# Four slots to a loop round, four row buffers, and scatters behind the query block copies

## The chip, the cores and the metric

The kernel runs on one core of a Trainium2 chip, in one launch. The metric is the device time of that launch in microseconds. The engines are called PE (matmuls and transposes), PEld (its weight loads), DVE (vector), ACT (activation), POOL (GpSimd) and SP (a queue that only issues DMAs here). They run side by side and are ordered by semaphores alone.

## What is computed

One layer of cross attention and a mixture of experts, in float32, over 64 sequences of 128 tokens with 128 features:

```python
x = x + xattn(layernorm(x), ctx, ctx, mask, ...)   # 16 heads of 8, keys and values from ctx (64 x 120 x 128)
x = x + ffn(layernorm(x), Wr, W1, b1, W2, b2)      # 8 experts, hidden 512, the best 2 of each token
# ffn: probs = softmax(x @ Wr.T); topv, topi = top_k(probs, 2)
#      out = sum over the two experts e of topv[e] * (gelu(x @ W1[e] + b1[e]) @ W2[e] + b2[e])
```

## The kernel before, in words

**Stages.** The attention works on chunks of two sequences, 32 chunks (NCH). A chunk passes through a pipeline of slots: in slot s the five engines work on chunk s+3 (norm), s+2 (transposes), s+1 (projections, scores by query, row maxima), s (scores by key, exponentials, values), s-1 (second norm, router logits) and s-2 (top two, place of each token). Each engine has its own body for a slot, and `slots` (L236 to L244) runs it: slots -2 to 3 written out, slots 4 to 27 in a loop of twelve rounds of two slots, slots 28 to 33 written out. Then 39 tiles of 512 routed tokens go through the experts (`tiles`, L246 to L254: tiles -1 to 3 written out, 4 to 35 in sixteen rounds of two, 36 to 39 written out), and a last stage adds both expert outputs to each token.

**Counting.** `At` (L29 to L45) is the slot number as pair and parity; `count` and `uses` turn it into semaphore values, in registers where the slot is in a loop. Buffers that are used in turns exist twice and are chosen by parity.

**Query blocks.** For chunk s+1, DVE writes the dense queries qs and keys ks (L601). SP copies them by four DMAs each into the block tensors kb and qb (L347, semaphores kblk and qblk). PE computes scores by query (L1138), DVE takes the row maxima (mx, L606), PE turns them (L1254), DVE writes the negated maxima in a high and a low part (negm, L782 and L784), and SP copies these two rows into qb (L353). Ahead of that SP waits for the block copies (L350), since both write qb. Then the scores by key may start (L1148, in the next slot).

**Routing.** The second norm goes into `rows` (L709), of which there are two buffers, 128 x 2 x 2 x 132. POOL copies the row for the token's second expert and writes its number (L494 to L497). DVE finds the places (L663 to L685); its last step writes `posi` at the end of slot s for chunk s-2. POOL then scatters the chunk's rows to DRAM, `xd`, in four indirect DMAs (L504, semaphores scat), as the last work of its slot. `rows` and `posi` of a chunk may be written again when the scatters of the chunk two before have landed (L684, L707).

**POOL's order in a slot** is: add of the output bias for chunk s+2 (L470), split of xcT into high and low parts (L478, L480), in slots 0, 1 and 28 to 33 the split of one expert's weights (L486, L488; SP stores them by L358 and then loads the next by L317 and L318), row copy of chunk s-1, scatters of chunk s-2. DVE does the normalisation of the heads first in its slot (L566, L570), and PE turns the result (L1126) ahead of the first scores by key.

Of the kernel before, what the change touches and what calls it, by code (L numbers as in the profile page):

```python
# [23 lines left out]
P = 128  # L24
# [4 lines left out]
class At:  # L29


    def __init__(self, pair, parity):
        self.pair, self.parity = pair, parity

    def __add__(self, k):
        n = self.parity + k
        return At(self.pair + n // 2 if n // 2 else self.pair, n % 2)

    def count(self, each, more=0):

        return self.pair * (2 * each) + (self.parity * each + more)

    def uses(self, each, more=0):

        return self.pair * each + (each + more)  # L45


def moe_attention(nc, x, ctx, mask, Wq, bq, Wk, bk, Wv, bv, Wo, bo, Wr, W1, b1, W2, b2, out):
# [23 lines left out]
    with ExitStack() as st:  # L72
        sb = lambda name, shape, dt=F32: st.enter_context(nc.sbuf_tensor(name, shape, dt))
        sem = lambda name: st.enter_context(nc.semaphore(name))
        two = lambda name: [sem(f"{name}{k}") for k in range(2)]

# [5 lines left out]
        rows = [sb(f"rows{k}", [P, 2, 2, ROW]) for k in range(2)]  # L82
# [66 lines left out]
        posi = [sb(f"posi{k}", [P, 4], I32) for k in range(2)]  # L149
# [71 lines left out]
        scat, rows2, ids_done = two("scat"), sem("rows2"), sem("ids_done")  # L221
# [14 lines left out]
        def slots(eng, body):  # L236

            for s in range(-2, 4):
                body(At(s // 2, s % 2), s)
            with eng.Fori(2, NCH // 2 - 2) as pair:  # L240
                body(At(pair, 0), None)
                body(At(pair, 1), None)
            for s in range(NCH - 4, NCH + 2):
                body(At(s // 2, s % 2), s)  # L244

        def tiles(eng, body):  # L246

            for t in range(-1, 4):
                body(At(t // 2, t % 2), t)
            with eng.Fori(2, NT // 2 - 1) as pair:  # L250
                body(At(pair, 0), None)
                body(At(pair, 1), None)
            for t in range(2 * (NT // 2 - 1), NT + 1):
                body(At(t // 2, t % 2), t)  # L254
# [26 lines left out]
        def _(sp):  # L281
# [30 lines left out]
            def slot(s, n):  # L312
# [23 lines left out]
                if exists(n, 1):  # L336
# [13 lines left out]
                    sp.wait_ge(qblk[c.parity], c.uses(64))  # L350
# [15 lines left out]
            for k in range(2):  # L366
                sp.wait_ge(scat[k], 64 * (NCH // 2))
# [62 lines left out]
        def _(pool):  # L430
# [21 lines left out]
            for k in range(2):  # L452
                g.memset(rows[k][:, :, :, D:ROW], 0.0).then_inc(kept, 1)
# [5 lines left out]
            pool.wait_ge(kept, 9)  # L459

            def slot(s, n):
# [19 lines left out]
                if n in WSLOTS:  # L481
                    e = WSLOTS[n]
                    pool.wait_ge(wraw_in, 32 * (e + 1))
                    if e >= 1:
                        pool.wait_ge(wsave, 16 * e)
                    g.tensor_scalar(wsp[:, 0], hid[:], 1.0, 0.0, ALU.mult, ALU.add).then_inc(wsplit, 1)  # L486
                    pool.wait_ge(wsplit, 2 * e + 1)
                    g.tensor_tensor(wsp[:, 1], hid[:], wsp[:, 0], ALU.subtract).then_inc(wsplit, 1)  # L488
                if exists(n, -1):
# [3 lines left out]
                    rw = rows[r.parity]  # L493
# [5 lines left out]
                if exists(n, -2):  # L499

                    r = s + -2
                    alone(pool, pos_done, r.count(1, 1))
                    for bk in range(4):
                        g.indirect_dma_start(xd, bass.IndirectOffsetOnAxis(ap=posi[r.parity][:, bk:bk + 1], axis=0),  # L504
                                             rows[r.parity][:, bk // 2, bk % 2, :], None,
                                             bounds_check=SPARE - 1, oob_is_err=False).then_inc(scat[r.parity], 16)
# [35 lines left out]
        def _(dve):  # L542
# [39 lines left out]
            def slot(s, n):  # L582
# [49 lines left out]
                def route(k):  # L632
# [18 lines left out]
                    elif k == 4:  # L651
                        dve.wait_ge(top_chain, r.count(6, 4))
                        v.tensor_tensor(rows[r.parity][:, :, :, D + 1], tope[:, :, 0:2],
# [9 lines left out]
                def position(k):  # L663
# [14 lines left out]
                    elif k == 2:  # L678
                        dve.wait_ge(pos_chain, r.count(3, 2))
                        v.tensor_reduce(posf[:, :], placed[:], op=ALU.add, axis=AX.X).then_inc(pos_chain, 1)  # L680
                    else:
                        dve.wait_ge(pos_chain, r.count(3, 3))
                        if exists(n, -4):
                            dve.wait_ge(scat[r.parity], r.uses(64, -64))  # L684
                        v.tensor_copy(posi[r.parity][:, :], posf[:, :]).then_inc(pos_done, 1)  # L685
# [13 lines left out]
                def norm_x1():  # L699

                    if exists(n, -1):
# [4 lines left out]
                        if exists(n, -3):  # L706
                            dve.wait_ge(scat[m.parity], m.uses(64, -64))  # L707
                        for b in range(2):
                            last = v.tensor_scalar(rows[m.parity][:, b:b + 1, 0, 0:D], xres[:, bass.ds(m.count(2, b), 1), :],  # L709
# [68 lines left out]
                if exists(n, 1):  # L778
# [3 lines left out]
                    v.tensor_scalar(negm[k][:, 0, :], nsrc, -1.0, None, ALU.mult).then_inc(nm_split, 1)  # L782
                    dve.wait_ge(nm_split, c.count(2, 1))
# [26 lines left out]
            slot(At(-2, 1), -3)  # L810
# [52 lines left out]
            dve.wait_ge(kept, 9)  # L863
# [76 lines left out]
        def _(act):  # L940
# [83 lines left out]
            def take_on(s, k):  # L1024
                act.wait_ge(ont_full, s.count(2, k + 1))
                if isinstance(s.pair, int) and s.count(2, k) == 0:
                    pass
                else:
                    act.wait_ge(wo_full, s.count(2, k))
# [37 lines left out]
        def _(pe):  # L1067
# [94 lines left out]
            def slot(s, n):  # L1162
# [20 lines left out]
                for t in range(8):  # L1183
# [53 lines left out]
                    if exists(n, -1) and t == 6:  # L1237
# [3 lines left out]
                        for b in range(2):  # L1241
                            last = t_.transpose(small[0][:, b * S:(b + 1) * S], rows[1 - s.parity][:, b, 0, 0:D], ident[:, :])
# [108 lines left out]
```

## Time and profile before

| | us |
|---|---|
| median of three runs | 1069.22 (1068.82 to 1069.47) |
| the profiled execution | 1072.87 |
| its span, first to last instruction | 1071.1 |
| PE, PEld busy | 830.9, 584.5 |
| DVE busy | 778.1 |
| ACT busy | 539.8 |
| POOL busy | 485.6 |

The busy times are sums over stages with different limits. The attention's loop lasts from about 138 to 588 us of the span, the tables of the routing are ready at about 692, and the experts start at about 707. The granted clock of TensorE was 0.922 of full speed over the whole span, 1.00 in the loop and 0.50 from 660 to 700 us.

### The profile page before, as it was taken

What the parts mean: (1) busy time and instruction counts of PE and PEld (TensorE: products, weight loads), DVE (VectorE), ACT (ScalarE), POOL (GpSimd) and SP (SyncE); (2) the same over time, 40 slices, a digit from 0 to 9 for tenths busy, and PEclk for the clock granted to TensorE, in tenths of its full rate; (3) what the DMA queues carried; (4) which work ended last, traced back from release to release, by engine and by line L of the source; (5) the groups of instructions that cost most, each with busy time, mean ns of one, the idle gap of its engine ahead of it and who ended that gap; (6) DMA issues with size and microseconds to landing.
All of it is one profiled execution on the core that took longest, in us unless ns stands there. A gap on an engine that the chain in (4) does not pass through costs nothing.

```text
span 1071.1 us, 23998 instructions
## 1 busy us (share of the span) xinstructions
PE 830.9 (78%) x5926; PEld 584.5 (55%) x5926; DVE 778.1 (73%) x2536; ACT 539.8 (50%) x1001; POOL 485.6 (45%) x705
## 2 busy tenths in 40 slices
PE   0587989898988989898998878149888888888700
PEld 0455666565656666565656654037666676767500
DVE  8865888888888888888888776626565656555525
ACT  1143555455555545455555443037677676777500
POOL 6222335343433435343343553704656676666620
PEclk9878999999999999999999896569999999999955
DMA  1234324233332423333232454466666666656359
GB/s 46 53 104 125 97 63 105 70 98 78 85 92 72 103 62 98 77 95 82 76 100 73 135 144 130 136 202 199 202 192 213 192 210 199 215 178 201 113 160 311
DMA packets 154718, 138.82 MB, mean 130 GB/s; under 512 B 25742, under 2 KB 122363, under 8 KB 153660
## 3 DMA queue, kind: packets, MB, share of 16 engines
q1 hardware_dynamic: 137148, 117.15, 38.6%
q0 software_dynamic: 9088, 17.07, 4.6%
q10 hardware_dynamic: 8448, 4.20, 1.3%
q8 instruction: 14, 0.23, 0.1%
q14 instruction: 20, 0.16, 0.0%
HBM read 72.61 MB, written 33.92 MB: 99 GB/s over the span
## 4 chain that ended last, share of the span: by engine, by line
PE 36%; DVE 22%; issue 14%; DMA 12%; SPq 7%; POOL 5%; ACT 3%; DVEq 1%; POOLq 1%; ACTq 0%
DVE mx L606 6%; DMA b2tile<-bsb 5%; PE bank L1148 5%; POOL yd L536 4%; PE bank L1158 4%; PE bank L1138 3%; DVE vyy L623 3%; PE bank L1098 3%; PE bank L1121 2%; PE bank L1100 2%; PE bank L1099 2%; DMA wsp<-yd 2%; DMA kb<-ks 2%; DMA qb<-negm 2%; DVE rows L709 1%
## 5 line engine op out<-in xcount | busy, mean ns | idle before, releaser
L536 POOL DMA_INDIRECT yd<-vs,idn x156 | 162.9, 1044 | 108.1 <-DVE vs L914 70.5
L504 POOL DMA_INDIRECT xd<-rows,posi x128 | 126.2, 986 | 159.6 <-DVE posi L685 124.0
L969 ACT ACTIVATE pt<-bank 120x512 f32<-120x512 f32 x256 | 145.6, 596 | 104.8 <-PE bank L1148 104.1
L894 DVE TENSOR_TENSOR qb<-hid,qb 128x512 fp32r<-128x512 f32 x156 | 108.1, 693 | 114.6 <-ACT hid L1054 114.3
L606 DVE TENSOR_REDUCE mx<-bank 128x4 f32<-128x480 f32 x256 | 160.9, 649 | 12.5 <-PE bank L1138 12.5
L1051 ACT ACTIVATE qb<-bank,b1tile 128x512 fp32r<-128x512 f32 x156 | 107.7, 690 | 78.3 <-PE bank L1313 72.1
L1138 PE MATMUL bank<-kb,qs 128*128 128x480 f32 x256 | 103.6, 449 | 47.3 <-DVE mx L606 35.3
L1148 PE MATMUL bank<-qb,ks 128*120 128x512 f32 x256 | 123.0, 501 | 6.4 <-DMA qb<-negm 6.2
L1158 PE MATMUL bank<-pt,vs 120*32 120x128 f32 x2048 | 113.8, 296 | 3.3 <-ACT pt L969 1.4
L1054 ACT ACTIVATE hid<-bank,b1tile 128x512 f32<-128x512 f32 x156 | 106.5, 683 | 0.0
L1138 PEld LDWEIGHTS bank<-kb,qs 128*128 128x128 f32 x256 | 48.2, 198 | 89.0 <-DVE mx L606 68.1
L1296 PE MATMUL bank<-qb,kb 128*128 128x512 f32 x156 | 71.3, 457 | 31.7 <-DMA b2tile<-bsb 29.1
L494 POOL TENSOR_SCALAR rows<-rows 128x256 f32<-128x256 f32 x32 | 13.1, 411 | 141.9 <-DVE rows L709 141.9
L962 ACT ACTIVATE part<-bank,rowselq 128x512 fp32r<-128x512 f32 x64 | 44.1, 688 | 62.7 <-PE bank L1104 62.0
L1148 PEld LDWEIGHTS bank<-qb,ks 128*120 128x120 f32 x256 | 45.3, 187 | 52.7 <-issue 33.2
L601 DVE TENSOR_TENSOR qs<-bank,part 128x512 fp32r<-128x512 f32 x64 | 44.3, 692 | 35.6 <-ACT part L962 33.5
L1158 PEld LDWEIGHTS bank<-pt,vs 120*32 120x32 f32 x2048 | 41.3, 110 | 51.3 <-issue 21.9
L962 ACT ACTIVATE part<-bank,rowselk 128x480 fp32r<-128x480 f32 x64 | 42.4, 662 | 46.6 <-PE bank L1102 45.7
L1311 PE MATMUL bank<-kb 128*128 128x512 f32 x156 | 62.7, 402 | 2.1 <-DMA b1tile<-bsb 1.7
L1313 PE MATMUL bank<-kb 128*128 128x512 f32 x156 | 62.7, 402 | 0.0
L1312 PE MATMUL bank<-kb 128*128 128x512 f32 x156 | 61.8, 396 | 0.0
L1299 PE MATMUL bank<-qb,kb 128*128 128x512 f32 x156 | 61.7, 395 | 0.0
(192 smaller groups left out, 2047.2 us busy)
## 6 DMA issues: line engine op xcount, KB each, us to landing
kb<-wd SPq DMA_DIRECT2D x78, 512.0 KB
qb<-qs SPq DMA_DIRECT2D x128, 128.0 KB, 2.4
kb<-ks SPq DMA_DIRECT2D x128, 120.0 KB
rows<-xd SPq DMA_DIRECT2D x39, 264.0 KB, 2.7
wd<-wsp SPq DMA_DIRECT2D x8, 1024.0 KB, 4.9
xres<-in_x SPq DMA_DIRECT2D x32, 128.0 KB, 2.1
hid<-in_L_ffn_W SPq DMA_DIRECT2D x16, 256.0 KB
pt<-yd SPq DMA_DIRECT2D x16, 256.0 KB, 5.5
```

What stands on the lines that cost most here:

```text
L504: g.indirect_dma_start(xd, bass.IndirectOffsetOnAxis(ap=posi[r.parity][:, bk:bk + 1], axis=0), rows[r.parity][:, bk // 2, bk % 2, :], None ...
L536: g.indirect_dma_start(yd, bass.IndirectOffsetOnAxis(ap=idn[k][:, j:j + 1], axis=0), yrow[k][:, j, :], None, bounds_check=2 * NTOK - 1, oo ...
L606: v.tensor_reduce(mx[:, b, gg, :], wide[(4 + u) % 3][:, 0:J * KL].rearrange("p (j k) -> p j k", j=J), op=ALU.max, axis=AX.X).then_inc(w_fr ...
L894: v.tensor_tensor(hhl[:, 1, c, :], hid[:, c % 2, :], hhl[:, 0, c, :], ALU.subtract).then_inc(h_lo, 1)
L962: a.activation(dst, src, ACT.Identity, scale=rowsel[1 - u // 2][:, 0:1]).then_inc(w_part, 1)
L969: a.activation(pt[t % NP][:].rearrange("p j q -> p (j q)"), scores[t % 2][0:KL, :], ACT.Exp, scale=SCALE).then_inc(exp_done, 1)
L1051: a.activation(hhl[:, 0, c, :], bank[c][:, :], ACT.Gelu, bias=bias).then_inc(h_hi, 1)
L1054: a.activation(hid[:, c % 2, :], bank[c][:, :], ACT.Gelu, bias=bias).then_inc(h_val, 1)
L1138: t_.matmul(wide[(4 + u) % 3][:, 0:J * KL].rearrange("p (j k) -> p j k", j=J), qs[c.parity][:, b, g, :], kb[c.parity][:, g, :, b * KL:(b + ...
L1148: t_.matmul(scores[t % 2][0:KL, :].rearrange("p (j q) -> p j q", j=J), ks[s.parity][:, g, b * KL:(b + 1) * KL], qb[s.parity][:, b, g, :, : ...
L1158: last = t_.matmul(heads[R * j:R * j + R, g * S:(g + 1) * S], vs[s.parity][:, b, G * g + j, :], pt[t % NP][:, j, :], start=True, stop=True ...
L1296: t_.matmul(y[:, :], w[:, 0, 1, cs], hhl[:, 0, c, :], start=c == 0, stop=False)
```

## The change

Rounds of the two loops hold four slots, or four tiles. They cover the same slots (4 to 27, six rounds) and tiles (4 to 35, eight rounds) as before, and the same ones are written out. `At` counts in quads and phases; `count` and `uses` give the same values as before, and `turns` counts the uses of a buffer that exists four times. `rows`, `posi` and `scat` exist four times, and DVE's two waits for landed scatters look four chunks back.

POOL scatters chunk s-3 in slot s, behind the splits and ahead of the row copy, and waits first until the block copies of chunk s+1 have landed. In the last slots the chunks left over follow without that wait. SP no longer waits for these copies ahead of negm's; DVE does, between the two steps of negm.

```diff
 class At:
-    def __init__(self, pair, parity):
-        self.pair, self.parity = pair, parity
+    def __init__(self, quad, phase):
+        self.quad, self.phase, self.parity = quad, phase, phase % 2
...
     def count(self, each, more=0):
-        return self.pair * (2 * each) + (self.parity * each + more)
+        return self.quad * (4 * each) + (self.phase * each + more)
     def uses(self, each, more=0):
-        return self.pair * each + (each + more)
+        return self.quad * (2 * each) + (self.phase // 2 * each + each + more)
+    def turns(self, each, more=0):
+        return self.quad * each + (each + more)
...
         def slots(eng, body):
             for s in range(-2, 4):
-                body(At(s // 2, s % 2), s)
-            with eng.Fori(2, NCH // 2 - 2) as pair:
-                body(At(pair, 0), None)
-                body(At(pair, 1), None)
+                body(At(s // 4, s % 4), s)
+            with eng.Fori(1, NCH // 4 - 1) as quad:
+                for phase in range(4):
+                    body(At(quad, phase), None)
...
                     sp.wait_ge(nm_split, c.count(2, 2))
-                    sp.wait_ge(qblk[c.parity], c.uses(64))
                     for half in range(2):
...
+            def scatter(r):
+                alone(pool, pos_done, r.count(1, 1))
+                for bk in range(4):
+                    g.indirect_dma_start(xd, bass.IndirectOffsetOnAxis(ap=posi[r.phase][:, bk:bk + 1], axis=0),
+                                         rows[r.phase][:, bk // 2, bk % 2, :], None,
+                                         bounds_check=SPARE - 1, oob_is_err=False).then_inc(scat[r.phase], 16)
...
+                if exists(n, -3) and (n is None or n <= NCH):
+                    if exists(n, 1):
+                        alone(pool, qblk[1 - s.parity], (s + 1).uses(64))
+                    scatter(s + -3)
                 if exists(n, -1):
                     r = s + -1
...
-                if exists(n, -2):
-                    r = s + -2
-                    alone(pool, pos_done, r.count(1, 1))
-                    for bk in range(4):
-                        g.indirect_dma_start(...)
+                if n is not None and n >= NCH:
+                    scatter(s + -2)
...
                     v.tensor_scalar(negm[k][:, 0, :], nsrc, -1.0, None, ALU.mult).then_inc(nm_split, 1)
+                    dve.wait_ge(qblk[k], c.uses(64))
                     dve.wait_ge(nm_split, c.count(2, 1))
```

## Rows read from the trace of the kernel before

**Rows 1.** The page: the span, and the chain's shares by engine.

```profile
span 1071.1 us, 23998 instructions
...
PE 36%; DVE 22%; issue 14%; DMA 12%; SPq 7%; POOL 5%; ACT 3%; DVEq 1%; POOLq 1%; ACTq 0%
```

**Rows 2.** Windows: busy us and instructions of PE, PEld, DVE, ACT, POOL; clock; DMA share, GB/s.

```profile
309.17:346.41 37.24, 33.69 (x293) 22.69 (x293) 32.53 (x133) 19.82 (x41) 15.02 (x23) 1.00 0.33 85
...
652.70:692.50 39.80, 18.72 (x116) 10.47 (x116) 28.19 (x115) 7.63 (x16) 24.00 (x25) 0.50 0.44 140
```

**Rows 3.** The chain of waits in one loop slot: start us, us, what.

```profile
306.28 0.04 SPq L350
...
306.98 2.15 DMA qb<-negm
```

**Rows 4.** SP's timeline in a loop slot (start, us, what), and L347's landings.

```profile
333.94 2.57 SPq L347 DMA_DIRECT2D qb<-qs  x4
...
DMA to landing us min/median/max: 2.3/2.4/3.8
```

**Rows 5.** DVE's timeline in the same stretch.

```profile
326.72 0.26 DVE L566 RECIPROCAL rden<-bank 128x16 f32<-128x16 f32 x1 [0.29 <-PE bank L1121]
...
340.22 0.59 DVE L709 TENSOR_SCALAR rows<-xres,mv,y 128x128 f32 x2
...
342.88 0.28 DVE L782 TENSOR_SCALAR negm<-bank 32x128 fp32r<-32x128 f32 x1
```

**Rows 6.** Branches of the slots loop, L240: ns min/median/max, first and last start.

```profile
L240 PEldq COMPARE_BRANCH  x12: 76/208/231, 175.5 to 585.0; - x12
...
L240 DVEq COMPARE_BRANCH  x12: 50/56/67, 177.0 to 586.5; - x12
```

**Rows 7.** POOL's timeline in the same stretch.

```profile
327.31 1.03 POOL L504 DMA_INDIRECT xd<-rows,posi  x1 [4.17 <-DVE posi L685]
...
331.19 0.97 POOL L504 DMA_INDIRECT xd<-rows,posi  x1 [0.30 <-issue]
...
335.11 1.28 POOL L480 TENSOR_TENSOR xcTl<-xcT,xcTh 128x512 fp32r<-128x512 f32 x1 [0.16 <-POOL xcTh L478]
340.97 0.41 POOL L494 TENSOR_SCALAR rows<-rows 128x256 f32<-128x256 f32 x1 [4.58 <-DVE rows L709]
```

**Rows 8.** A scatter beside DVE: POOL's timeline, DVE's, and all of L616.

```profile
655.20 0.97 POOL L504 DMA_INDIRECT xd<-rows,posi  x1 [2.22 <-issue]
...
655.51 0.17 DVE L755 TENSOR_SCALAR ve<-mv 128x4 f32<-128x4 f32 x1
655.72 0.46 DVE L616 TENSOR_SCALAR nve<-ve 128x4 f32<-128x4 f32 x1
...
L616 DVE TENSOR_SCALAR nve<-ve x36: 158/158/457, 16.8 to 672.0; 128x4 f32<-128x4 f32 x36
```

**Rows 9.** DMA queues: the page's instruction queues; then all queues, 170 to 588 us.

```profile
q8 instruction: 14, 0.23, 0.1%
q14 instruction: 20, 0.16, 0.0%
...
q1 hardware_dynamic: 50646, 28.84, 27.8%
q0 software_dynamic: 2816, 5.95, 4.4%
```

**Rows 10.** The end: chain in slot 30; POOL's, DVE's and SP's timelines after it.

```profile
635.15 5.10 DMA kb<-ks
...
674.15 1.07 POOL L486 TENSOR_SCALAR wsp<-hid 128x1024 fp32r<-128x1024 f32 x1
...
673.58 1.66 DVE L626 SCALAR_TENSOR_TENSOR y<-vyy,y 128x4 f32<-128x4 f32 x1
...
675.47 2.19 DVE L623 TENSOR_TENSOR vyy<-yy,nve 128x4 f32<-128x4 f32 x1
...
662.27 0.35 SPq L358 DMA_DIRECT2D wd<-wsp  x1
```

More of the change, by code:

```diff
@@ L75, in moe_attention @@
         two = lambda name: [sem(f"{name}{k}") for k in range(2)]
+        four = lambda name: [sem(f"{name}{k}") for k in range(4)]
         xres = sb("xres", [P, B, D])
@@ L81, in moe_attention @@
         xn = [sb(f"xn{k}", [P, 2, D]) for k in range(2)]
-        rows = [sb(f"rows{k}", [P, 2, 2, ROW]) for k in range(2)]
+        rows = [sb(f"rows{k}", [P, 2, 2, ROW]) for k in range(4)]
         xcT = [sb(f"xcT{k}", [P, N2 + KW]) for k in range(2)]
@@ L148, in moe_attention @@
         posf = sb("posf", [P, 4])
-        posi = [sb(f"posi{k}", [P, 4], I32) for k in range(2)]
+        posi = [sb(f"posi{k}", [P, 4], I32) for k in range(4)]
         idf = sb("idf", [P, 4])
@@ L365, in _ @@
                 sp.dma_start(xd[bass.ds(row, TB), :].rearrange("(p n) w -> p n w", p=P), zrows[:, :, :]).then_inc(tail_done, 16)
-            for k in range(2):
-                sp.wait_ge(scat[k], 64 * (NCH // 2))
+            for k in range(4):
+                sp.wait_ge(scat[k], 64 * (NCH // 4))
             sp.wait_ge(wsave, 16 * E)
@@ L451, in _ @@
             g.memset(zrows[:, :, D:D + 1].bitcast(I32), NOWHERE).then_inc(zrow_done, 1)
-            for k in range(2):
+            for k in range(4):
                 g.memset(rows[k][:, :, :, D:ROW], 0.0).then_inc(kept, 1)
@@ L705, in norm_x1 @@
                             dve.wait_ge(x2t_full, s.count(1, -1))
[L706 to L707 removed]
+                        if exists(n, -5):
+                            dve.wait_ge(scat[m.phase], m.turns(64, -64))
                         for b in range(2):
[L709 removed]
+                            last = v.tensor_scalar(rows[m.phase][:, b:b + 1, 0, 0:D], xres[:, bass.ds(m.count(2, b), 1), :],
                                                    mv[:, 2 + b, 0:1], ys[1][:, 2 + b:3 + b], ALU.subtract, ALU.mult)
@@ L1025, in take_on @@
                 act.wait_ge(ont_full, s.count(2, k + 1))
-                if isinstance(s.pair, int) and s.count(2, k) == 0:
+                if isinstance(s.quad, int) and s.count(2, k) == 0:
                     pass
@@ L1241, in slot @@
                         for b in range(2):
-                            last = t_.transpose(small[0][:, b * S:(b + 1) * S], rows[1 - s.parity][:, b, 0, 0:D], ident[:, :])
+                            last = t_.transpose(small[0][:, b * S:(b + 1) * S], rows[(s + -1).phase][:, b, 0, 0:D], ident[:, :])
                         last.then_inc(x2t_full, 1)
```

39 lines of the change are left out of this document (18 added, 21 removed).

## The prediction

> **What bounds the kernel now.** I read the page first: the span, and the shares of the chain by engine [rows 1]. No engine has even half of it, so the chain changes hands all the time; the limit has to be read stage by stage. The stretches of the windows view come next [rows 2]: in the loop over slots two slots take 37.24 us with DVE busy 32.5 and PE 33.7 us; the last stretch before the experts, 652.7 to 692.5, has PE busy only 18.7 of 39.8 us, and DVE 28.2. The DMA engines are a third full in the loop.
>
> The chain of waits of one slot [rows 3] shows the handover that sets the period: the row maxima on DVE, then negm, then two small DMAs on SP's queue, 2.15 us in flight, then the first by-key matmul. The reader should see that the scatters to xd are not on it, nor the query block copies. The block copies of this slot are issued from 333.94 on [rows 4]; the fourth starts about 0.6 before the end of that row and lands 2.4 later, so at 333.94 + 2.57 - 0.6 + 2.4 = 338.3, five microseconds before the next negm at 342.88 [rows 5]. So two of the three things that the change touches lie beside the path in the loop, and what it can win or lose there is indirect: the ports that POOL and DVE share, the sequencers, and the size of the loop.
>
> **The change part by part.** (1) The wait for the block copies leaves SP and goes to DVE, between the two negm steps. On SP one step of 0.04 us and 0.04 of issue lie on the chain [rows 3]: -0.08 us in each slot where the landing comes last. On DVE it stands behind a wait of 5 us ago, and ahead of one that waits for the first negm step in any case; cover: that step's 0.28 us. Behind it on DVE are only the second negm step and the router. If the cover is too short it costs the same 0.08. Half as many branches: PE's branch takes 0.21 us, DVE's 0.06 [rows 6]; PE's lies ahead of the projections of every second slot, and six of twelve go. Together between -1.9 (24 x 0.08) and 0; I take -1.0, as a branch not taken wins only what the DMA landing leaves open.
>
> (2) The scatters. In slot s POOL now scatters chunk s-3 behind the split of xcT and ahead of the row copy, and waits for the block copies of s+1. Today the first starts at 327.31 and the fourth ends at 331.19 + 0.97, 4.85 us later [rows 7]. After the change POOL is free at 335.11 + 1.28 = 336.39 [rows 7], waits until 338.3, and the first scatter starts some 1.0 later (today it stands 0.9 behind the end of posi; one more register wait is added), 339.3, the last ends at 344.2. Queued behind them: the row copy (340.97 now, then about 344.3), and the add of bob of the next slot, which needs xn, ready at about 345. Nobody waits for the copied rows but POOL's own next scatter two slots later, and the third and fourth buffer give that room; the split that ACT and PE wait for comes 10 us after. So nothing queued on POOL gets onto the path. What moves is what DVE meets. Under today's scatters DVE does work off the path. Under the new ones it does the maxima and the norm of L709, two steps, 0.59 us together, from SBUF to SBUF [rows 5], on the path. The nearest row for that pair is L616, the same kind of instruction on 4 columns: normally 0.158, but 0.457 when it starts 0.52 us into a scatter, and its end is that scatter's end, 656.17 [rows 8]. So the second half of a scatter, some 0.45 of each 1.27 us, holds such a step up. Bounds: 0, if L709 falls into first halves, and 0.45 for each slot if it always starts at the worst point. In this slot the held stretch is 339.8 to 340.3 and L709 starts at 340.22; I take 0.1 us x 24 slots = +2.4, with +10.8 as the other end. The steps that read PSUM, the maxima above all, show no such thing, and the split of xcT, which holds DVE up too, doesn't move.
>
> (3) The loop of four slots. In the loop today no instruction is fetched: from 170 to 588 us the DMA view has the two data queues alone, while the page counts 14 fetches on q8 and 20 on q14 in all [rows 9]. q8 is TensorE's with 16 KB each (0.23 MB in 14), q14 the others' with 8 KB. The built program of before has 253 instructions in DVE's loop, 64 bytes each, 16.2 KB. Starting where it does, it lies in three pieces of 8 KB, and the piece behind it had been fetched too: four pieces held, and the branch back finds its piece. With four slots it has about 490 instructions (twice 253, some register sums less, a wait for each slot more), 31 KB in five pieces. No row shows DVE holding five. TensorE holds its loop of 662 instructions, 42 KB, and doubles it also. Bounds for DVE's branch back: nothing if the pieces are held, and from 2.15 us (negm's DMA, the nearest small transfer [rows 3]) to 4 us if it has to fetch. I take 2.1: DVE's branch is at about 177.0 + 4 x 37.2 = 325.9 [rows 2, 6], so its next step, L566, starts at 328.0, not at 326.72 [rows 5]; its idle time before it is within that. PE waits for it with the transpose that stands before the first by-key matmul, so some 1.4 us (328.1 with the wake-up, less 326.7) go onto the path, for 5 branches back: +7.0. If it is held: 0. That is the largest and least certain term. I take it because the four pieces are the most that DVE is seen to hold, and a piece more is fetched ahead each time.
>
> The Trainium skill (Runtime: NRT & Kernel Launch, section on instruction fetch mechanics) says that every engine but TensorE has 32 KiB of instruction memory, TensorE 128, in two lines of 16 KiB, and that a taken branch to a page outside it waits for a fetch. The trace agrees on fetches ahead, but its 8 KB pieces and TensorE's 42 KB loop without a fetch speak against two lines only. By 32 and 128 KiB in total the sum would be the one that I take; by two lines TensorE would fetch too.
>
> (4) The end. In the slots from 28 on, POOL also splits the expert weights, today behind the scatters. The split then stands in DVE's way: 1.66 us in L626 at 673.58 and 2.19 in L623 at 675.47 [rows 10], 3.5 us of pure waiting (two steps of 0.16 off). The split of 674.15 had been free to start once its weights were there, about 7 us after the write at 662.27 [rows 10], so near 669. After the change no scatter stands ahead of it: it meets other DVE work, of which I take 1.0 us as lost, and the split of the slot before starts about 1.0 earlier, an estimate by the same count. That is -2.5 - 1.0. In slot 30 the key block copies take 5.10 us to land, on the chain, with a scatter beside them [rows 10]; the scatter's own share of the DMA engines is 4.4% of 418 us over 22 scattered chunks [rows 9], 0.8 us each: -0.8. Sum -4.3, between -6 and 0.
>
> (5) The experts. Their loop covers the same tiles 4 to 35 in eight rounds instead of sixteen; branches and register sums fall away where SP and POOL set the pace in part: -1.0, between -3 and +3, since that stage repeats no tile exactly. Two more memsets of 0.16 us on POOL at the start are behind memsets that DVE already waits out: 0.
>
> Sum: -1.0 + 2.4 + 7.0 - 4.3 - 1.0 = +3.1. The profiled execution took 1072.87 us (span 1071.1), 3.65 over the median of the runs, 1069.22; its durations give differences, which I put on the median: **1072.3 us**.
>
> **The rivals.** (A) DVE holds the larger loop, so term 3 falls away. For it: TensorE's 42 KB loop. Against: four pieces of 8 KB are all that DVE is seen with. It gives -3.9: **1065.3 us**, faster. It turns on how much is held: from a fifth piece up.
>
> (B) Scatter and DVE exclude each other for all of a scatter, not its second half. The Trainium skill (SBUF — State Buffer, the text on the shared pair) says the pair of ports is held for the whole instruction, against DVE steps in a two-port mode. As a mechanism here: L709's two steps would meet a scatter in almost every slot and wait up to 0.5 us more; with the routing steps behind it, 0.45 x 24 = +10.8 where I have +2.4. Against it: L755 ended normally inside the first half of a scatter, at 655.51 it took 0.17 us, and only L616 behind it was held [rows 8]. It gives **1080.7 us**. TensorE fetching at its branch too costs about the same (5 x 1.5 more) and counts here.
>
> (C) The scatters' traffic does delay transfers of the path today. Price 0.8 us a slot, 24 slots, -19: **1053 us**. Against it: in the loop the chain passes through the negm copy alone, and the key copies are ready before PE asks.
>
> (D) The new wait doesn't wait, because the copies land before POOL gets there: 336.39 against 338.3 says it waits 1.9 us; without it the scatters start at 337.4 and the held stretches fall on other steps, same time within 2 us. It changes no chance.
>
> **How the numbers follow.** Forecast 0.50, A 0.35, B 0.10, C 0.05. A measurement of this kernel tells about 0.2% from no change, 2.1 us. Forecast, own range 1066 to 1078: a tenth of it is faster, a third same, the rest slower. A: two thirds faster, the rest same. Faster 0.05 + 0.23 + 0.05 = 0.33, slower 0.28 + 0.10, and a little of A, 0.40, same 0.27. The range 1062 to 1080 leaves out C, half of B and the far end of A.
>
> **What would show each step.** In the profile after: fetches on q14 in the middle of the slots loop, and L566 late in every fourth slot by over 1 us (term 3; none of both says A); L709's two steps longer than 0.59 us in most slots (term 2); the period of the other slots at 18.6 us; L626 and L623 near 0.16 in the last slots, and the span from 588 to the tables shorter by about 4 us (term 4). The forecast is wrong if the loop's period changes in every slot, or if the experts' stage moves by more than 3 us.

## The result, and the profile after

| | before | after |
|---|---|---|
| median | 1069.85 us (10 runs, 1067.31 to 1074.69) | 1084.86 us (10 runs, 1080.60 to 1088.52) |
| ratio, 95% interval | | 1.0132 (1.0109 to 1.0155) |
| profiled execution | 1072.87 | 1090.24 |
| its span | 1071.1 | 1087.8 |

The kernel became 15 us slower: 1.3%. The prediction was 1072.3 with a range up to 1080, so the sign of its sum held and the size did not. The line numbers of after are others: its slots loop is L245, L566 is now L576, L709 is L719, L504 is L469, and L1098, L1126 and L1148 (first key projection, the transpose after L570, scores by key) are L1109, L1137 and L1159.

The page of after (queues: packets, MB, share), which answers to [rows 1, 9]:

```profile
span 1087.8 us, 23595 instructions
...
q14 instruction: 55, 0.45, 0.1%
q8 instruction: 17, 0.28, 0.1%
...
PE 32%; DVE 23%; issue 16%; DMA 13%; SPq 7%; POOL 5%; ACT 2%; DVEq 1%; POOLq 1%; ACTq 0%
```

q14 has 55 fetches of code where before had 20. The chain's shares by engine differ from [rows 1] by 4 points at most (PE 32% for 36%, issue 16% for 14%): where the loss lies can't be read from them. The DMA view of after from 170 to 588 us shows where the fetches lie, where before had none [rows 9]:

```profile
q1 hardware_dynamic: 49048, 27.98, 28.9%
q0 software_dynamic: 2816, 5.95, 4.3%
q14 instruction: 33, 0.27, 0.2%
q8 instruction: 3, 0.05, 0.1%
```

**Where the time went** can be read off one row, the branches of the slots loop (ns min/median/max, first and last start):

```profile
L245 PEldq COMPARE_BRANCH  x6: 83/215/234, 212.0 to 599.5; - x6
...
L245 DVEq COMPARE_BRANCH  x6: 55/63/63, 213.6 to 601.1; - x6
```

DVE's last branch is 387.5 us behind its first, five rounds of four slots: 77.5 us a round. Before, eleven rounds of two took 409.5 us [rows 6], so 74.45 us for four slots. That is 3.05 us a round, 15.2 us in five. Of the 16.7 us between the two spans the rest is +2.1 behind the last branch (1087.8 - 601.1 against 1071.1 - 586.5) and -0.6 ahead of the loop.

**One branch back**, DVE's timeline (start, us, what; in brackets its idle time before):

```profile
290.83 0.66 DVE L705 TENSOR_SCALAR xn<-xres,mv,y 128x128 f32 x2
291.41 0.15 DVE L695 CAST posi<-posf 128x4 int32<-128x4 f32 x1
294.29 0.26 DVE L576 RECIPROCAL rden<-bank 128x16 f32<-128x16 f32 x1 [2.72 <-issue]
294.58 0.29 DVE L580 TENSOR_TENSOR on<-bank,rden 128x128 f32<-128x128 f32 x1
```

In undisturbed slots L576 starts 0.1 us (after, 272.91 to 273.00) to 0.45 us (before, L566 [rows 5]) behind the step of posi; here it is 2.9. Here DVE is idle for 2.72 us, and `<-issue` says that nothing which the profile shows held it, no semaphore either. The chain of waits in the same place, and PE's timeline:

```profile
291.03 0.06 DVEq L245
...
291.49 0.08 DVE posi L695
291.57 2.37 issue
293.94 0.05 DVEq L245
...
294.29 0.27 DVE rden L576
...
295.32 0.40 PE bank L1159
...
297.84 0.21 PE bank L1109
```

```profile
292.32 0.28 PE L1113 MATMUL bank<-augx,augk 128*128 128x256 f32 x1
295.02 0.30 PE L1137 MATMUL bank<-ident,on 128*128 128x128 f32 x1 [2.41 <-DVE on L580]
```

The branch is taken at 291.03. The next instruction of DVE's sequencer comes at 293.94, 2.9 us later. The DMA view of just these 2.9 us has one packet of code:

```profile
q14 instruction: 1, 0.01, 0.9%
```

In the trace it starts 1.1 us behind the branch and takes 0.44 us; DVE goes on 1.4 us behind its end. The next packet starts 0.7 us after that and holds nothing up. It is the same at each of the five branches back: the packet that DVE is waiting for starts 1.1 us behind the branch. PE waits 2.41 us for DVE with L1137, ahead of the first scores by key. The windows of after (busy us and instructions of PE, PEld, DVE, ACT, POOL; clock; DMA share, GB/s) show what PE does next:

```profile
293.90:296.20 2.30, 1.18 (x5) 0.72 (x5) 1.88 (x8) 0.66 (x2) 0.00 (x0) 0.97 0.22 61
296.20:299.50 3.30, 3.12 (x22) 2.33 (x21) 1.93 (x15) 0.71 (x2) 0.00 (x0) 0.50 0.51 113
299.50:309.50 10.00, 8.98 (x80) 5.47 (x79) 7.95 (x27) 5.99 (x11) 2.97 (x4) 1.00 0.30 65
```

Behind its idle stretch TensorE runs for some 3 us at a granted clock of 0.50, its lower level of 1.2 GHz, with 3.12 of 3.30 us busy; then it is at 1.00 again. That happens behind four of the five branches. Behind the fourth, taken at 446.78, TensorE waits as long (2.37 us) and the clock stays up:

```profile
446.78:465.57 18.79, 14.96 (x135) 9.73 (x133) 13.94 (x54) 9.49 (x20) 5.57 (x10) 1.00 0.33 79
```

The chain has L1109's matmuls at 0.21 us in the slow stretch, where they are 0.12 apart at full clock. Measured between the first scores by key of neighbouring slots, the slot that holds the branch back takes 21.0 us where a slot of before takes 18.6 (+2.4), the slot behind it 19.4 to 19.9 where the clock fell and 18.5 where it didn't, 19.4 in the mean (+0.8), the other two 18.4 and 18.6 (-0.2). The sum is +3.0, the 3.05 of the branch rows.

**The other steps.** L719's two steps, which the moved scatters were to hold up, and POOL's timeline in an undisturbed slot:

```profile
L719 DVE TENSOR_SCALAR rows<-xres,mv,y x64: 330/339/499, 95.8 to 692.8; 128x128 f32 x48, 128x128 f32<-128x128 f32 x16
```

```profile
322.15 1.28 POOL L492 TENSOR_TENSOR xcTl<-xcT,xcTh 128x512 fp32r<-128x512 f32 x1 [0.16 <-POOL xcTh L490]
326.48 1.03 POOL L469 DMA_INDIRECT xd<-rows,posi  x1 [3.05 <-DMA qb<-qs]
```

The median of L719 is 339 ns, against 337 for L709 in before; the longest is 499, against 347. The first scatter starts at 326.48, behind 3.05 us of idle time that ends on the block copies; the prediction had 2.9 (336.39 to 339.3). The last slots, DVE's timeline and the chain, which answer to [rows 10]:

```profile
676.54 2.23 DVE L636 SCALAR_TENSOR_TENSOR y<-vyy,y 128x4 f32<-128x4 f32 x1
...
687.04 1.66 DVE L663 TENSOR_TENSOR rows<-tope,tinv 128x4 f32<-128x4 f32 x1
```

```profile
651.64 5.16 DMA kb<-ks
```

The expert weights' split still holds a step of DVE for 2.23 and another for 1.66 us. It meets other lines than before, no fewer. The key block copy still takes 5.16 us. The windows of slots 28 to 31, from there to the tables, and of tiles 0 to 37:

```profile
602.72:669.31 66.59, 54.99 (x419) 36.77 (x419) 49.85 (x190) 28.59 (x59) 29.31 (x34) 0.84 0.44 120
669.31:707.17 37.86, 18.65 (x116) 10.48 (x116) 26.58 (x114) 7.51 (x16) 25.01 (x25) 0.50 0.44 143
733.61:1024.48 290.87, 255.68 (x1209) 197.75 (x1210) 174.84 (x263) 210.66 (x341) 185.46 (x287) 0.99 0.64 198
```

104.45 us for the first two together; in before the same two stretches (588.21 to 692.30) take 104.09. The tiles take 290.87, in before (717.03 to 1007.87) 290.84.

### The profile page after: what moved, and what is told of

Same layout as the page of the kernel before. It is cut to its first block, busy times and chain, and to the rows that moved or that the text cites. A ratio compares the mean times of both kernels' runs of the same rounds, so it can differ in the third digit from the quotient of the medians.

```text
span 1087.8 us, 23595 instructions
## 1 busy us (share of the span) xinstructions
PE 836.9 (77%) x5926; PEld 589.9 (54%) x5926; DVE 769.0 (71%) x2536; ACT 540.0 (50%) x1001; POOL 487.3 (45%) x707
## 4 chain that ended last, share of the span: by engine, by line
PE 32%; DVE 23%; issue 16%; DMA 13%; SPq 7%; POOL 5%; ACT 2%; DVEq 1%; POOLq 1%; ACTq 0%
DVE mx L616 6%; DMA b2tile<-bsb 6%; PE bank L1159 5%; POOL yd L546 4%; PE bank L1169 4%; PE bank L1149 3%; DMA qb<-negm 3%; DMA wsp<-yd 2%; DVE vyy L633 2%; PE bank L1109 2%; PE bank L1132 2%; PE bank L1111 2%; PE bank L1110 2%; DMA kb<-ks 2%; DVE rows L719 1%
## 5 line engine op out<-in xcount | busy, mean ns | idle before, releaser
L469 POOL DMA_INDIRECT xd<-rows,posi x128 | 127.0, 992 | 111.4 <-DMA qb<-qs 56.8
L616 DVE TENSOR_REDUCE mx<-bank 128x4 f32<-128x480 f32 x256 | 160.8, 648 | 8.9 <-PE bank L1149 8.5
L1159 PE MATMUL bank<-qb,ks 128*120 128x512 f32 x256 | 124.7, 508 | 6.0 <-DMA qb<-negm 4.9
L490 POOL TENSOR_SCALAR xcTh<-xcT 128x512 fp32r<-128x512 f32 x32 | 20.5, 639 | 214.7 <-ACT xcT L1014 214.7
L1307 PE MATMUL bank<-qb,kb 128*128 128x512 f32 x156 | 71.3, 457 | 32.2 <-DMA b2tile<-bsb 30.6
L1159 PEld LDWEIGHTS bank<-qb,ks 128*120 128x120 f32 x256 | 46.0, 190 | 52.3 <-issue 32.5
L1322 PE MATMUL bank<-kb 128*128 128x512 f32 x156 | 62.3, 399 | 1.5 <-DMA b1tile<-bsb 1.5
L1324 PE MATMUL bank<-kb 128*128 128x512 f32 x156 | 62.1, 398 | 0.0
L1310 PE MATMUL bank<-qb,kb 128*128 128x512 f32 x156 | 61.8, 396 | 0.0
L1308 PE MATMUL bank<-qb,kb 128*128 128x512 f32 x156 | 61.7, 395 | 0.0
```

What stands on the lines that cost most here:

```text
L616: v.tensor_reduce(mx[:, b, gg, :], wide[(4 + u) % 3][:, 0:J * KL].rearrange("p (j k) -> p j k", j=J), op=ALU.max, axis=AX.X).then_inc(w_fr ...
L1159: t_.matmul(scores[t % 2][0:KL, :].rearrange("p (j q) -> p j q", j=J), ks[s.parity][:, g, b * KL:(b + 1) * KL], qb[s.parity][:, b, g, :, : ...
L1307: t_.matmul(y[:, :], w[:, 0, 1, cs], hhl[:, 0, c, :], start=c == 0, stop=False)
```

## The experiments

The first theory, from the trace of after: nearly all of the loss is VectorE's code, fetched again at each branch back, and TensorE's clock behind it. Its rivals: the moved scatters, TensorE's doubled loop, or a stall of another kind. A second question is how large a round may be.

| run | what | median us | ratio to before (95%) | four slots, us |
|---|---|---|---|---|
| e1_dve_four | before, VectorE's rounds of four | 1088.92 | 1.0166 (1.0134 to 1.0199) | 78.0 |
| e2_others_four | before, the other three's rounds of four | 1071.11 | 0.9992 (0.9973 to 1.0011) | 74.3 |
| e3_old_place | after, scatters at the old place | 1085.59 | 1.0141 (1.0111 to 1.0171) | 77.6 |
| e4_back_edge_named | after, VectorE's branch told ahead | 1067.88 | 0.9976 (0.9954 to 0.9999) | 74.3 |
| e7_named_old_place | e4, scatters at the old place | 1068.73 | 0.9967 (0.9951 to 0.9983) | 74.1 |
| e8_named_at_once | e4, scatters without the new wait | 1066.66 | 0.9947 (0.9929 to 0.9965) | 74.0 |
| e5_padded_in_three | before, 14 instructions more a round | 1079.50 | 1.0077 (1.0052 to 1.0102) | 75.5 |
| e6_padded_in_four | the same, loop moved | 1075.50 | 1.0043 (1.0027 to 1.0059) | 75.4 |
| e9_more_in_three | before, 34 more a round | 1116.43 | 1.0413 (1.0375 to 1.0450) | 82.1 |
| e10_more_in_four | the same, loop moved | 1155.28 | 1.0768 (1.0730 to 1.0805) | 88.6 |
| e11_all_named_at_once | e8, three more branches told ahead | 1070.21 | 0.9991 (0.9971 to 1.0010) | 74.1 |
| e12_before_all_named | before, four branches told ahead | 1078.86 | 1.0080 (1.0050 to 1.0109) | 75.0 |

The last column is the distance of VectorE's first and last branch over the rounds between them, put on four slots; before has 74.45. The ratios are to runs of before on the same chip, whose median there was 1070.7 to 1071.6.

### Which engine's loop

```diff
         def slots(eng, body):
+            per = 4 if eng.engine.name in ("DVE",) else 2      # e1; e2: PE, Activation, Pool
...
-            with eng.Fori(2, NCH // 2 - 2) as pair:
-                body(At(pair, 0), None)
-                body(At(pair, 1), None)
+            with eng.Fori(4 // per, (NCH - 4) // per) as group:
+                for phase in range(per):
+                    body(At(group, phase, per), None)
```

`At` takes `per` as well and counts by it; that part of the edit isn't shown.

> The kernel before, in which VectorE alone goes round its slots loop once in four slots; the other engines keep rounds of two, the scatters and the row buffers are as before. Theory 1 (what the changed kernel lost is VectorE's code: at each of its five branches back the trace of the changed kernel has no VectorE instruction for 2.7 us, two packets on q14, TensorE idle for 2.4 us and then at half its clock): the loss comes with this edit alone. Per round a slot of 21.0 in place of 18.6 us and one of about 19.6 in place of 18.6, so 3.4 us, in five rounds +17: 1082 to 1088 us. Theory 2 (the loss comes from the moved scatters or from TensorE's longer loop): within 2 us of before. By the prediction's own size of the fetch (1.4 us a round) it would be +7, 1077.

> The kernel before, in which TensorE, ScalarE and GpSimd go round their slots loop once in four slots; VectorE and SyncE keep rounds of two. Theory 1: these engines find their code in place at the branch (no fetches inside the loop in the trace of the changed kernel but VectorE's), and half of TensorE's branches of 0.21 us go: 0 to -2.5 us, 1067 to 1070. Theory 2 (the longer loop of TensorE costs too): +5 or more, 1075 or above.

e1 is 1.66% slower than before, +17.3 us on the median: 1088.92, just above the 1082 to 1088 of theory 1. DVE's timeline at its branch (its L686 is the step of posi, L567 the reciprocal) shows the stall of after, with the scatters, row buffers and waits of before:

```profile
291.10 0.16 DVE L686 CAST posi<-posf 128x4 int32<-128x4 f32 x1
294.02 0.26 DVE L567 RECIPROCAL rden<-bank 128x16 f32<-128x16 f32 x1 [2.76 <-issue]
```

e2 is the same as before: TensorE's loop of 1313 instructions in place of 661, ScalarE's of 212 and GpSimd's of 118 cost nothing at their branches, and gain no more than the interval covers. So the loss is VectorE's loop alone. (SyncE's loop was lengthened in neither; it is in e4, which is no slower than before.)

e3 takes after and puts only the scatters back:

```diff
-                if exists(n, -3) and (n is None or n <= NCH):
-                    if exists(n, 1):
-                        alone(pool, qblk[1 - s.parity], (s + 1).uses(64))
-                    scatter(s + -3)
                 if exists(n, -1):
...
-                if n is not None and n >= NCH:
+                if exists(n, -2):
                     scatter(s + -2)
```

> The changed kernel with its four-slot rounds, four row buffers and VectorE's wait for the query block, but the scatters go back to the end of GpSimd's slot, for chunk s-2, without a wait for the query block. Theory 1: the fetch stall stays, so it is the slower kernel still, 1082 to 1090, within some 3 us of the changed kernel; the undisturbed pairs of slots go back from 37.0 to the 37.2 us of before (+0.2 x 12 pairs, +2.5 us), the slots 28 to 31 take 64.5 in place of 66.6 us (-2), the end is longer by 1.7. Theory 2 (the moved scatters cost the time): 1070 to 1075.

It stays as slow as after (1.0141 against 1.0132), with 33 fetches on q14 in the loop. The pairs of undisturbed slots went to 36.87 us, not back to 37.2: the 0.2 us that after wins there isn't from the scatters' place. Its stretch of slots 28 to 31 took 66.55 us like after's, not 64.5. But these stretches lie between 64.3 and 68.8 us in all the profiles, so 2 us there say nothing about the scatters.

### The branch told ahead

```diff
-            with eng.Fori(1, NCH // 4 - 1) as quad:
+            with nc.Fori(1, NCH // 4 - 1, engines=bass.OrderedEngineSet([eng.engine]),
+                         hint_back_edge=eng.engine.name == "DVE") as quad:
```

> The changed kernel, with one instruction more ahead of VectorE's slots loop that tells its sequencer ahead of time where the loop's branch goes back to. Nothing else is changed. Theory 1, if the instruction does what its name says: the 2.7 us without an instruction after each of the five branches shrink to under 0.5 us, TensorE's clock holds, and 13 to 17 us come back: 1067 to 1073; what is left over before is slots 28 to 31 and the tables. If the instruction moves the fetch only in part, in between. Theory 2 (the stall isn't the code's): no change, 1083 to 1087.

The added instruction stands first in each round rather than ahead of the loop (505 a round where after has 504). 1067.88 us, ratio 0.9976: the loss is gone. The same place on DVE in e4 (L696 is posi, L577 the reciprocal), and its q14 row from 170 to 588:

```profile
287.07 0.15 DVE L696 CAST posi<-posf 128x4 int32<-128x4 f32 x1
287.68 0.26 DVE L577 RECIPROCAL rden<-bank 128x16 f32<-128x16 f32 x1 [0.46 <-PE bank L1133]
```

```profile
q14 instruction: 29, 0.24, 0.2%
```

The code is fetched nearly as often (29 packets in place of 33, five a round in place of six), yet DVE goes on after the branch: its idle time is 0.46 us and ends on TensorE. DVE's sequencer has its next instruction 0.5 us behind the branch, and the first packet behind the branch starts at 1.15, so what DVE needed had come before; in both kernels the last packet ahead of the branch starts some 8.5 us before it. Which piece a packet holds the trace doesn't say. The packets themselves cost nothing that shows; what costs is to ask for the loop's first piece only when the branch is taken.

### How large a round may be

VectorE's body is left as before, with n waits more on a semaphore that stands already, and the loop is placed at a chosen instruction of a piece of the code (8 KB, 128 instructions, counted from 0):

```diff
-            with eng.Fori(2, NCH // 2 - 2) as pair:
-                body(At(pair, 0), None)
-                body(At(pair, 1), None)
+            vector = eng.engine.name == "DVE"
+            with nc.Fori(2, NCH // 2 - 2, engines=bass.OrderedEngineSet([eng.engine]),
+                         head_slot={eng.engine: 40} if vector else None) as pair:   # e6, e10: 108
+                for parity in range(2):
+                    body(At(pair, parity), None)
+                    if vector:
+                        for _ in range(14):                                        # e9, e10: 34
+                            eng.wait_ge(ident_done, 2)
```

> The kernel before, with 14 waits on a semaphore that stands already at the end of each of VectorE's slots (257 instructions a round become 285), and VectorE's loop placed so that its first instruction is number 40 of a piece of the code: the round ends at number 325 and lies in three pieces of 128. Both theories: no fetch inside the loop. The 28 waits lengthen VectorE's round of 37.2 us by 28 x about 50 ns = 1.4 us, most of it in its idle time: 0 to +16 us over 22 slots, taken +5, 1075.

> The same kernel as the one with the loop at number 40, the loop of two slots placed at number 108 instead: the round ends at number 393, its last 9 instructions lie in a fourth piece. Theory A (VectorE holds four pieces, and one of them is the next one, fetched ahead, so that a round may span three): each of the 11 branches back is held as in the four-slot loop, about 3.4 us each, +25 to +37 us over its twin, 1100 to 1112. Theory B (a round may span four pieces): as its twin, within 2 us.

This pair didn't ask its question: two waits in a row became one instruction, so a round had 271 and not 285, and from number 108 it ended at 379, still in three pieces. Neither fetched at its branches. Both were slower than before, e5 by 8 us where 5 was taken, e6 by 4. e6 came out 0.3% below e5, with nearly the same rounds (75.4 and 75.5); that difference lies elsewhere and isn't explained. The pair was repeated with 34 waits a slot:

> The padded pair again with 34 waits at the end of each of VectorE's slots: the trace of the first pair had 271 instructions a round, 14 more than before's 257 and not 28, so its round from number 108 ended at 379, still in three pieces of 128. 34 a slot should make 291. Here the loop begins at number 40 of a piece and ends at 331, in three pieces: no fetch in the loop by either theory; the first pair's 28 waits cost 0.2 us a slot, so these some 0.5, +11 us, 1080 to 1086.

> The same loop placed at number 108: 291 instructions end at 399, the last 15 in a fourth piece. Theory A (four pieces are held with the one fetched ahead, so a round may span three): a fetch at each of 11 branches back, 2.4 us of stall each and a slot at a lower clock behind it, +25 to +37 us over its twin, 1105 to 1122. Theory B (a round may span four pieces, and what the four-slot round of 504 lacks is a fifth): as its twin within 2 us.

e9, at number 40: the instruction queue from 170 to 588, DVE's timeline around a branch, and the branch row.

```profile
q14 instruction: 1, 0.01, 0.0%
```

```profile
363.05 0.16 DVE L690 CAST posi<-posf 128x4 int32<-128x4 f32 x1
364.61 0.26 DVE L571 RECIPROCAL rden<-bank 128x16 f32<-128x16 f32 x1 [1.40 <-issue]
```

```profile
L241 DVEq COMPARE_BRANCH  x13: 50/56/69, 137.8 to 630.5; - x13
```

Its one fetch belongs to the first round. e10, at number 108: the same, and the chain of waits at a branch.

```profile
q14 instruction: 48, 0.39, 0.3%
```

```profile
359.97 0.05 DVEq L247
360.02 0.05 issue
360.14 0.06 DVEq L241
360.20 3.04 issue
```

```profile
363.59 0.26 DVE L571 RECIPROCAL rden<-bank 128x16 f32<-128x16 f32 x1 [4.98 <-issue]
```

```profile
L241 DVEq COMPARE_BRANCH  x13: 53/63/69, 140.0 to 671.3; - x13
```

Rounds have 291 instructions in both. At number 40 nothing is fetched at a branch; at number 108, where the last 15 instructions lie in a fourth piece, 48 packets are fetched in that stretch, and behind each branch there is nothing for 2.7 to 3.6 us (3.04 in these rows). By the branch rows the loops last 492.7 and 531.3 us: 38.6 us more for 11 branches back, 3.5 us each, and the medians differ by 38.9. Theory A holds a little above its upper end. Number 108 by itself isn't the cause: e6 begins there too and fetches nothing.

The reading that fits is that VectorE holds four pieces of 128 instructions, of which one is the piece fetched ahead, so a round may touch three. In e10 a packet starts 0.4 to 0.7 us ahead of each branch back, when the round has come to its fourth piece, and another 1.0 to 1.9 us behind it, which DVE waits for: the piece ahead was a fifth, and the loop's first was gone. In e9 the piece ahead is the fourth; it is fetched once, in the first round, 8.3 us ahead of the branch, and stays. After's round of 504 touches at least four wherever it stands.

e9 itself is +46 us over before, not +11 as expected. The chain of e10 has the added waits in turns of 0.05 us L247 and 0.05 us issue, so 17 instructions a slot take 1.7 us; they stand at the end of DVE's slot, right ahead of L571, and there the slack is short. TensorE's clock adds to it. PE's timeline in e9, and the windows of two rounds:

```profile
344.14 0.30 PE L1131 MATMUL bank<-ident,on 128*128 128x128 f32 x1 [1.43 <-DVE on L575]
```

```profile
261.91:301.61 39.70, 33.39 (x292) 22.63 (x292) 31.96 (x132) 20.13 (x41) 15.02 (x23) 1.00 0.30 79
301.61:342.79 41.18, 34.88 (x292) 23.72 (x292) 31.96 (x132) 20.11 (x41) 15.01 (x23) 0.96 0.29 76
```

Behind idle stretches of only 1.3 to 1.5 us the clock falls to 0.50 for some 3 us in nearly every round of two slots. The one round between 180 and 630 that has none of it (from 261.91) takes 39.7 us, the others about 41.1. So of the 1.9 us that e9 is longer in a slot than before, by that round 1.2 come from the waits and 0.7 from the clock. That both twins have this is why only their difference is used.

### The scatters' place and the new wait, without the stall

e7 is e4 with e3's edit. e8 is e4 with the wait alone taken out:

```diff
                 if exists(n, -3) and (n is None or n <= NCH):
-                    if exists(n, 1):
-                        alone(pool, qblk[1 - s.parity], (s + 1).uses(64))
                     scatter(s + -3)
```

> The changed kernel with VectorE's branch back told ahead (as in the last run before this one), and the scatters at the end of GpSimd's slot again, for chunk s-2, without the wait for the query block: what the new place and the wait are worth, without the stall over them. From the undisturbed pairs (36.87 us with the old place, 37.01 with the new): the old place is 0.14 us a pair better, x 14 = -2 us against the same kernel with the new place, 1066. If the moved scatters keep off the query block's copies as the change means, the other way: +1 to +3, 1069 to 1071.

> The changed kernel with VectorE's branch back told ahead, and the scatters at the start of the slot but without GpSimd's wait for the query block's copies. Theory: GpSimd's 4 us of wait a slot end, the scatters go 3 to 4 us sooner and lie beside the copies of the key and the query block; these land in 2.4 and 2.1 us where the path doesn't hang on them, so the time is within 2 us of the same kernel with the wait, 1066 to 1070. If the wait protects the copies as the change means: their landing grows toward 5 us and the time by 0.5 to 1 us a slot, 1082 or more.

The group of scatters on the page of after, then on that of e8 (busy, mean ns | idle before, what ended it), and how the copies into qb, negm's among them, land in e8 (min/median/max):

```profile
L469 POOL DMA_INDIRECT xd<-rows,posi x128 | 127.0, 992 | 111.4 <-DMA qb<-qs 56.8
```

```profile
L470 POOL DMA_INDIRECT xd<-rows,posi x128 | 126.7, 990 | 36.5 <-issue 33.6
```

```profile
DMA to landing us min/median/max: 2.1/2.1/3.1
```

The wait of 56.8 us for the block copies is gone, the copies still land in 2.1 us at the median (2.4 in after), and at most in 3.1 (3.7 in after). The three kernels are at 0.9976, 0.9967 and 0.9947 of before with intervals that overlap; their rounds are 74.3, 74.1 and 74.0 us. So neither the place nor the wait wins anything, and the wait may cost up to 0.3 us a round. e8 is the best version found: 0.5% faster than before (0.9947, interval 0.9929 to 0.9965).

### The other engines' branches told ahead

In e11 and e12 the flag is set for TensorE, ScalarE and GpSimd too (`hint_back_edge=eng.engine.name != "SP"`), on e8 and on before.

> The kernel with scatters at once and VectorE's branch told ahead, with the branches of TensorE, ScalarE and GpSimd told ahead too. TensorE's taken branch is 0.21 us and stands in the path once in four slots (18.7 in place of 18.4 us in that slot): if telling it ahead saves that, 0.2 x 6 = -1.3 us, 1065; if the branch costs its own 0.2 us anyway, no change, 1066.7; an added instruction a round costs 0.05 us, nothing.

> The kernel before with the branches back of TensorE, VectorE, ScalarE and GpSimd told ahead. Its code is in place at every branch (no fetches between 170 and 588 us), so by the theory of the code nothing is to be had but a part of TensorE's 0.2 us a branch: 12 branches, 0 to -2.4 us, 1069 to 1071.5. If the telling itself were what makes the changed kernel with it fast, before would gain its 4 us too: 1067.

Nothing is gained, and both came out above what was expected. e11 is at 0.9991 of before where e8 is at 0.9947, and the intervals don't meet, so it is some 0.4% slower than e8; its rounds are those of e8 (74.1 and 74.0), so the loss isn't in the rounds, as far as one profile of each shows. In before, where no branch fetches, telling it ahead costs 0.8%: 75.0 us a round of four slots in place of 74.45, and slots 28 to 31 took 68.8 us in this profile. So it is not the telling by itself that makes e4 fast. Why e11 and e12 are slower was not followed.

## Why the prediction was wrong

**The step that failed is term 3, in its size.** Its mechanism was right in each part: VectorE's code, a fetch in each of five branches back, none on TensorE, L566 late by over 1 us in every fourth slot. It gave 1.4 us a round, +7.0; the rounds of after cost 3.05 each, +15.2, and e1, which has this term alone, +3.6. Three pieces of the 1.4 were too small:

- The fetch. I took 2.1 us, from the flight of a 16 KB copy of data [rows 3], and had 4 us as the upper bound. It took 2.9 from branch to next instruction, 2.8 to 3.7 in e10. The packet itself takes 0.44 of that; 1.1 us pass before it starts and 1.4 behind it.
- What follows it. After the fetch DVE must still run four instructions of its sequencer before it can start L576, 293.94 to 294.29, 0.35 us; I had nothing for them.
- TensorE's clock, which I didn't have at all. 2.4 us of idle time sent it to 0.50 for some 3 us behind four of the five branches, and the next slot was 0.8 us longer in the mean. Before's stretch with a poorly filled TensorE stood at 0.50 in [rows 2]; that row should have been read as a price on any new stall of TensorE.

With 2.4 + 0.8 - 0.2 a round the sum would have been 3.1 - 7.0 + 15 = +11, 1080, at the edge of the range. The range was too narrow for its own bound: 4 us for the fetch are 1.9 us more in each of five rounds, so it should have reached about 1082.

The count behind term 3 stood on "the four pieces are the most that DVE is seen to hold". That was only the absence of evidence, and was given 0.35 of doubt; e9 and e10 now show it. The Trainium skill (Runtime: NRT & Kernel Launch, on instruction fetch mechanics) gives 32 KiB for such an engine in two lines of 16 KiB. Four pieces of 8 KB make the same total, and the runs agree with that. Two lines of 256 instructions disagree with them: the code comes in packets of 8 KB, in after 125 to 129 instructions apart from the third of a round on, and e9's round of 291 would fill both lines and leave no room for the piece ahead, yet nothing is fetched again. (That e10 fetches would not decide it: where number 0 lies in such a line no trace shows.) That its 128 KiB hold TensorE's round of 1313 instructions agrees with e2.

**Rival A** is out: a fifth piece isn't held. **Rivals B and C** are out: e3 has the scatters back and is as slow as after, and e8 moves them over other work again with the same rounds. TensorE, which rival B had fetching too, has no packet on q8 at its branches. **Rival D**: the wait does wait, and as said there it changes nothing.

**Term 1**, -1.0: by e2, e3 and the undisturbed slots it is right in size; after's undisturbed pairs are 0.2 us shorter, 12 of them would be -2.4. SP's wait on DVE costs nothing that shows.

**Term 2**, +2.4: the mechanism is there, the size is too high. From 150 to 585 us the mean of these steps is 344 ns in after and 354 in e4, against 337 in before and 339 in e7, which has the scatters at the old place: 0.3 us in all in after, 0.8 in e4. In e4 four steps that started 0.43 to 0.57 us into a scatter took 493 to 594 ns and ended with it, though one at 0.54 took 334. In e8 17 steps started within 0.06 us of a scatter's start and took 336 to 342. Most steps of after and e4 start in the last 0.3 us of a scatter, where little is left to be held for. By the rounds, e4 against e7 and e8 leaves 0.2 to 0.3 us a round, within what the runs can tell.

**Term 4**, -4.3: it didn't come. The step that failed is that a split moved from behind the scatters would lose its meetings with DVE. It met other steps, for 2.23 and 1.66 us, and the copy of the keys took 5.16 where 5.10 was to shrink by 0.8. The two stretches took 104.1 us before and 104.5 after. In the twelve other profiles they lie between 102 and 108 us, whatever the kernel has there, so nothing under 3 us can be read from them in one profile.

**Term 5**, -1.0: nothing, 290.87 against 290.84. From the tables to the first expert after took 26.4 us against 24.7; the twelve others have both values, so it isn't put down to the change.

In sum: -0.6 ahead of the loop, +15.2 in it, +2.1 behind, 16.7 in the spans, where the prediction had +3.1 with 4.3 + 1.0 of gains that didn't come, 8 us too little for the fetch and some 2 too much for term 2; the 2 us that are left are within what the stretches behind the loop differ by from profile to profile.

## What to carry to other kernels

Before a loop is unrolled further, count each engine's instructions in a round and look where the round begins: on VectorE, as here, it has to lie in three pieces of 128 instructions, or each branch back stalls it for about 3 us; the same loop moved by 68 instructions gained or lost 39 us. If it must be larger, tell the branch ahead for that engine alone; that took some 17 us of loss away here (1.0132 to 0.9976 of before). And where a new stall makes TensorE wait, 2.4 us in after and 1.4 in e9, look at the granted clock behind it and add the time at half clock: 0.8 us a round here, 1.4 in e9.

## What was not expected of the hardware

- The stall at a branch back whose piece isn't held is 2.9 us on VectorE and costs 3.1 to 3.6 us a round with TensorE's clock. The packet takes 0.44 us of it; the rest is the time before it starts and behind its end.
- 29 fetches inside the loop in e4 cost nothing, against 33 in after that cost 15 us: what is fetched ahead costs nothing that shows.
- Telling branches ahead that need no fetch isn't free: 0.8% in e12 with four engines, 0.4% in e11 with three. What makes it so is open.
- An instruction of the sequencer that only checks a semaphore takes 0.1 us with its issue, and 17 of them at the wrong end of VectorE's slot cost 1.9 us a slot (82.1 against 74.45 us for four), 0.7 of it by TensorE's clock.
- An idle stretch of 2.4 us of TensorE was followed by about 3 us at 0.50 of its clock four times out of five, and stretches of 1.3 to 1.5 us in e9 were in nearly every round. Behind e4's branches from 212 us on, with 0.46 us of idle time on VectorE in the rows shown, the clock stayed at 1.00.
